# Causal attention with sign-split softmax and an FFN: projections of keys and queries at every second slot, values projected into unused score banks

### What is the reference?

```python
q = rotary(x @ W_Q + b_Q); k = rotary(x @ W_K + b_K); v = x @ W_V + b_V      # per head
scores = where(causal, q @ k.T / sqrt(128), 0)
max_v = max(abs(scores)); sgn = sign(scores)
attn_w = sgn * exp(sgn * scores - max_v)
attn = attn_w / (sum(abs(attn_w)) + 1e-6)
out = sum over heads of (attn @ v) @ W_O + b_O
```

### What was edited?

Key and query projections move to slots 7, 1, 3 and 5 (one slot earlier than before, except the last, which stays), so that they stand behind `weigh_values` in every odd slot; the first of a sequence is issued ahead of slot 0. They keep the bank `mb` for themselves. Value projections move to slots 0 and 6 and write the upper bank of one half of `sc`, which the tiles 0 to 3 leave unused; the scores of tiles 4 and 5 wait until VectorE has read it. VectorE's readers follow one slot behind, and so do the later stages. Two of the four slots of a pair of heads at which VectorE splits loaded weights move from 13 and 18 to 11 and 14. On ScalarE the copy of the weighed values (`z_high`) goes ahead of the copy of the values (`v_high`).

```diff
-PJ_SLOTS, VP_SLOTS = (0, 2, 4, 5), (6, 7)
-W_SPLIT_SLOTS = (9, 13, 18, 20)
+VP_SLOTS = (0, 6)
+W_SPLIT_SLOTS = (9, 11, 14, 20)
...
 def pj_at(slot, last):
-    if slot < 0 or slot % TILES not in PJ_SLOTS or (last and slot >= SLOTS - TILES):
+    at = slot + 1
+    if at < 0 or at % 2 or (last and at >= SLOTS - TILES):
         return None
-    head, c = slot // TILES + 1, PJ_SLOTS.index(slot % TILES)
+    head, c = at // TILES + 1, at % TILES // 2
     return 4 * head + c, head, c
...
+        def v_bank(slot):
+            return sc[:, 1 if slot % TILES == 0 else 0, 512:1024]
...
-            def project_v(n, ring, unit, bank=None):
-                if bank is None:
-                    wait_bank()
-                    bank = mb
+            def project_v(n, ring, unit, bank):
...
-                bank_user[0] = (vraw_ready, n + 1)
-            def scores(tile, it):
+            def scores(tile, it, last=False):
                 head, i = tile // TILES, tile % TILES
+                vp = vp_at(TILES * head + (0 if i == 5 else -2), last)
+                if i in (4, 5) and vp:
+                    pe.wait_ge(vraw_ready, it * ITER_VP + vp[0] + 1)
...
-                    project_v(it * ITER_VP + n, pair % 2, unit)
+                    project_v(it * ITER_VP + n, pair % 2, unit, v_bank(s))
...
                 bank_user[0] = (vraw_ready, b * BATCH_VP + 4)
+                project_qk(b * BATCH_PJ + 4, 0, 1, 0)
                 for s in range(FIRST_SLOT):
...
+                if s % 2 == 0 and s >= 4 and not (last and s - 4 >= SLOTS):
+                    z_high((s - 4) // 2, it)
                 vp = vp_at(s - 2, last)
                 if vp:
                     n, pair, unit = vp
                     v_high(it * ITER_VP + n, pair % 2, unit)
-                if s % 2 == 0 and s >= 4 and not (last and s - 4 >= SLOTS):
-                    z_high((s - 4) // 2, it)
...
-                    v_bias(it * ITER_VP + n, pair % 2)
+                    v_bias(it * ITER_VP + n, pair % 2, v_bank(s - 1))
```

More of the change, by code:

```diff
@@ L474, in slot @@
                 if not (last and s + 2 >= SLOTS):
-                    scores(s + 2, it)
+                    scores(s + 2, it, last)
                 if s % 2 == 0 and s >= 4 and not (last and s - 4 >= SLOTS):
@@ L551, in _ @@
                     it = b * ITERS + g
-                    bank_user[0] = (parts_done, it * ITER_PJ + pj_at(FIRST_SLOT - 1, False)[0] + 1)
+                    bank_user[0] = (parts_done, it * ITER_PJ + pj_at(FIRST_SLOT - 2, False)[0] + 1)
                     for s in range(FIRST_SLOT, FIRST_SLOT + SLOTS):
@@ L769, in rotate_parts, with v_bias @@
                     .then_inc(parts_done, 1)
-            def v_bias(n, ring, bank=None):
+            def v_bias(n, ring, bank):
                 dve.wait_ge(vp_ready, n + 1)
                 dve.wait_ge(v_lo, n + 1)
-                bank = mb if bank is None else bank
                 for j in range(2):
```

### What does the profiler show before the change?

The page is one execution under the profiler, slowest core; times in us unless marked ns, Lnnn a source line. Parts: engine busy times, 40 slices in busy tenths (PEclk is TensorE's granted clock), DMA queues, the critical chain, the costliest instruction groups (busy, mean ns, idle before and its releaser), DMA issues.

```text
span 2445.0 us, 50352 instructions
## 1 busy us (share of the span) xinstructions
PE 2213.8 (91%) x14352; PEld 1966.1 (80%) x14352; DVE 2092.7 (86%) x5192; ACT 1720.3 (70%) x3651; POOL 1667.0 (68%) x1592
## 2 busy tenths in 40 slices
PE   5999999988899999997979999999798999999978
PEld 4888888877688888887868888888687888888867
DVE  6999999985799999998579999999857999999984
ACT  3777877783577777787347777777735777777763
POOL 3777877771577777786257777777526777777742
PEclk8999999999899999999989999999898999999999
DMA  4121222221212212122021112212202221122221
GB/s 122 52 54 49 53 56 55 51 66 44 58 51 56 55 51 55 48 54 78 27 69 50 49 51 55 55 51 55 70 27 68 55 56 49 50 51 55 55 65 35
DMA packets 83770, 134.77 MB, mean 55 GB/s; under 512 B 11936, under 2 KB 29984, under 8 KB 83488
## 3 DMA queue, kind: packets, MB, share of 16 engines
q1 hardware_dynamic: 83488, 131.29, 20.0%
HBM read 59.94 MB, written 4.19 MB: 26 GB/s over the span
## 4 chain that ended last, share of the span: by engine, by line
PE 36%; issue 28%; DVE 16%; POOL 10%; ACT 8%; DMA 1%; DVEq 1%; POOLq 0%; ACTq 0%; SPq 0%
PE zp L382 14%; PE mb L382 12%; PE sc L382 5%; PE tp L441 4%; DVE e_sb L803 4%; POOL e_sb L1038 3%; POOL v_sb L1081 3%; DVE raw L768 2%; POOL sg L1020 2%; ACT sg L599 2%; ACT sg L610 2%; DVE wt L722 2%; POOL swp L1026 1%; ACT e_sb L605 1%; DVE den L814 1%
## 5 line engine op out<-in xcount | busy, mean ns | idle before, releaser
L1038 POOL TENSOR_TENSOR e_sb<-e_sb,sg 128x128 f32<-128x128 f32 (+7 forms) x512 | 703.9, 1375 | 219.2 <-ACT e_sb L605 217.1
L382 PE MATMUL sc<-qk 128*128 128x512 f32 (+2 forms) x2304 | 556.5, 368 | 17.0 <-DVE neg_max L809 9.9
L382 PE MATMUL zp<-wt,v_sb 128*128 128x256 f32 x3840 | 515.1, 287 | 19.1 <-DVE acc L829 17.0
L382 PEld LDWEIGHTS zp<-wt,v_sb 128*128 128x128 f32 x3840 | 494.9, 195 | 38.5 <-issue 24.4
L605 ACT ACTIVATE e_sb<-e_sb,neg_max 128x128 f32<-128x128 f32 (+7 forms) x512 | 396.8, 775 | 103.4 <-DVE neg_max L809 103.2
L722 DVE TENSOR_TENSOR wt<-tp,wt 128x512 fp32r<-128x512 f32 (+3 forms) x768 | 400.7, 549 | 61.2 <-ACT wt L582 56.0
L382 PEld LDWEIGHTS sc<-qk 128*128 128x128 f32 x2304 | 378.6, 191 | 71.2 <-issue 13.6
L803 DVE CUSTOM_DVE_ANT_0 e_sb<-sc,sg 128x128 f32<-128x128 f32 (+7 forms) x512 | 383.9, 750 | 47.7 <-POOL sg L1020 41.5
L582 ACT ACTIVATE wt<-tp 128x512 fp32r<-128x512 f32 (+3 forms) x768 | 346.9, 487 | 92.9 <-PE tp L441 85.7
L599 ACT ACTIVATE sg<-sc 128x128 bf16<-128x128 f32 (+7 forms) x512 | 334.0, 652 | 101.9 <-PE sc L382 101.5
L382 PE MATMUL mb<-xt,wqkv 128*128 128x512 f32 x1440 | 384.7, 403 | 19.2 <-DVE raw L768 14.9
(11 more groups left out here) (75 smaller groups left out, 2943.9 us busy)
## 6 DMA issues: line engine op xcount, KB each, us to landing
swp<-raw SPq DMA_DIRECT2D x512, 128.0 KB, 2.3
w_stage<-w_attn SPq DMA_DIRECT2D x136, 256.0 KB, 3.1
e_sb<-x SPq DMA_DIRECT2D x5, 1024.0 KB, 5.3
bias_sb<-biases SPq DMA_DIRECT2D x34, 130.0 KB, 2.5
acc<-x SPq DMA_DIRECT2D x4, 1024.0 KB, 5.5
out<-acc SPq DMA_DIRECT2D x8, 512.0 KB, 3.5
swp<-w_gu SPq DMA_DIRECT2D x8, 352.0 KB, 3.3
raw<-w_gu SPq DMA_DIRECT2D x8, 352.0 KB, 4.9
```

The lines of the kernel that those rows point to most:

```text
L382: last = nc.tensor.matmul(dst, stat[a], mov[c], start=start and n == 0, stop=stop and n == 2, skip_group_check=not check)
L1038: nc.gpsimd.tensor_tensor(e, e, sg_tile(tile), ALU.mult).then_inc(w_ready, 1)
```

### How long did it take before?

| | |
|---|---|
| median of 3 runs | 2447.68 us (2446.85 to 2448.57) |
| profiled execution | 2447.13 us, span 2445.0 us |
| TensorE matmul busy | 2213.8 us, 91% |
| VectorE busy | 2092.7 us, 86% |
| ScalarE busy | 1720.3 us, 70% |
| GpSimd busy | 1667.0 us, 68% |

### What happened to the run time?

The kernel now needs 1.1% more time.

The changed kernel takes 2474.65 us (median of 4 runs, 2473.59 to 2475.18) against 2447.26 us of the kernel before beside it: ratio 1.0112, 95% interval 1.0095 to 1.0130. It is slower by 27 us. The profiled execution has a span of 2472.9 us against 2445.0.

A forecast was written before the change was run, and what follows sets the result against it. The prediction took TensorE to set the pace in the attention slots, VectorE close behind, so only TensorE's idle time could be won: 2447.7 - 39 - 26 + 23, about 2405 us, between 2362 and 2452.

The forecast's parts named there:

- Both waits for the one bank go, -39.: Consecutive projections: TensorE's waits for VectorE to empty `mb`, 33.4 us behind rotation passes and 6.0 behind value bias, vanish: -39.
- A third of the wait for the low part is won, -26.: Output projection: of TensorE's 79.3 us wait for the weighed values' low part, a third goes as projections stand between: -26.
- New waits of 0.36 us a head, +23.: Even slots: rotation passes between low part and negated maximum, with moved splits beside, add 0.36 us a head: +23.
- The counter-case named in the prediction: Slots 2 and 4: 1.48 us passes delay next scores about 1 us a head, 64 us; about 2472; slower 0.22.

### Why was the prediction wrong?

The forecast was 2405 us, faster; measured are 2474.65 us against 2447.26, slower by 1.1%. The main cause, as far as the runs show it, is the move of the key and query projections to odd slots, by way of VectorE's queue: it brought new waits of TensorE for VectorE, 78.7 us, where 23 were forecast. VectorE reads each of them one slot later in two passes of 0.74 us, so these passes now stand in every even slot, ahead of what TensorE needs next: the low part of the softmax weights and the accumulation, which set its banks free. TensorE's wait for the first of these (the low weights) grew from 10.8 to 40.2 us, that for the accumulation from 17.0 to 66.3.

How much of this hangs on the passes is shown by two pairs of runs. With the values in the score banks and nothing else of the change the kernel took 2419.10 us, so the rest of the change costs 55.6. With VectorE's two passes cut to 8 of 512 columns the changed kernel fell by 49.8 us, the one with the value banks alone by 22.9: 27 of the 55.6 us come from where the passes stand. With VectorE's splits of loaded weights cut in the same way they fell by 69.6 and 59.4: 10 us come from where the splits stand. (Taken as ratios to the kernel before on the same chip, 29 and 12.) With thin passes the wait for the low weights is back at 10.5 us, so its growth is theirs; that for the accumulation stays at 68.6 with thin passes and halves, to 32.6, with thin splits, so what makes it is shown only in part.

The order is plain in two timelines of VectorE from slot 4 on. After (start us, us):

```profile
1032.10 0.42 DVE L727 TENSOR_TENSOR zt<-zp,zt 128x256 fp32r<-128x256 f32 x1
1032.44 0.74 DVE L772 SCALAR_TENSOR_TENSOR raw<-mb,bias_sb,sin_t 128x512 f32<-128x512 f32 x1
...
1033.10 0.74 DVE L773 SCALAR_TENSOR_TENSOR raw<-mb,bias_sb,cos_t 128x512 f32<-128x512 f32 x1
...
1033.88 0.68 DVE L727 TENSOR_TENSOR wt<-tp,wt 128x512 fp32r<-128x512 f32 x1
1034.48 0.87 DVE L833 SCALAR_TENSOR_TENSOR acc<-zp,rinv,acc 128x256 f32<-128x256 f32 x2
```

With the value banks alone:

```profile
1004.66 0.42 DVE L725 TENSOR_TENSOR zt<-zp,zt 128x256 fp32r<-128x256 f32 x1
...
1005.62 0.69 DVE L725 TENSOR_TENSOR wt<-tp,wt 128x512 fp32r<-128x512 f32 x1 [0.42 <-ACT wt L585]
1006.23 0.87 DVE L832 SCALAR_TENSOR_TENSOR acc<-zp,rinv,acc 128x256 f32<-128x256 f32 x2
...
1008.11 0.74 DVE L770 SCALAR_TENSOR_TENSOR raw<-mb,bias_sb,sin_t 128x512 f32<-128x512 f32 x1
```

From the low part to the accumulation 2.38 us pass after, with the passes between, and 1.57 us there, 0.42 of them idle, with the passes behind it, under the weighing of values.

Point by point:

- "Both waits for the one bank go, -39." Half right. The wait behind the rotation passes (33.4 us) vanished, but VectorE's reading of the values (it adds their bias) now holds the first projection of each sequence, 20.4 us where it was 6.0, so that the two waits together fell by 19.0. Issuing that projection later took most of the 20.4 us away and left the time at 2473.50 us.
- "A third of the wait for the low part is won, -26." The row fell by more, from 79.3 to 39.9 us, but the two waits behind it rose by twice what it lost.
- "New waits of 0.36 us a head, +23." This is the step that failed. The accumulation and the low weights added 49.3 + 29.4 = 78.7 us of waiting, more than three times as much. The forecast looked at what stands between the low part and the negated maximum that the next scores need. It said that VectorE's spare 2.7 us a head is not evenly spread, but it took the 0.36 us from no row, and the low weights and the accumulation, which VectorE makes late in its even slot and TensorE asks for first in the odd one, were not in the sum.
- The sum held TensorE's busy time for constant; it grew by 8.1 us. Together: from a forecast of -42 to the +28.4 of the rows are 70 us, of which the new waits make 56, the bank 20 and the busy time 8, while the low part gives 13 back.
- The counter-case named in the prediction, that the passes in even slots eat the gain, gave 2472 us. The direction was right and the passes are part of it, but the wait was another: the scores waited 9.9 us for the negated maximum before, and after no row is left for it. That the size fits is luck.

Away from the starts and ends of a sequence these waits eat most of the gain and no more: two heads there (pairs 17 to 25 of the query tiles) take 62.5 us with the value banks alone, 63.3 to 63.4 after and 63.7 before. What makes the kernel slower than before lies in single places, and the largest is a stall. In slots 26 to 32 of each sequence a shift of 0.3 us lets VectorE's split of loaded weights begin just behind a GpSimd product, and it takes 1.29 us instead of 0.46, and the next operations likewise; TensorE idles 2.4 us, its granted clock is then 0.66 over 5 us, and the pairs from slot 24 to 36 take 22 us longer over the four sequences. Putting ScalarE's copy of the values first again, in three of four places, removed 16 of them: the split took 0.63 us and the kernel 2459.07 us. So 16 of the 27 us by which the change is slower go with ScalarE's new order, which the prediction did not weigh. They are not to be added to the 27 us of the passes: of those, too, about 20 lie in these same pairs, and taking either away removes most of the stall.

What stays open: with thin passes 28.6 us, and with thin splits 45, still lie between the changed kernel and the one with the value banks alone, in good part at the starts of sequences (6 and 12 us) and in pairs 26 to 48 (13 and 18 us). No run cuts passes and splits at once, and none moves the projections into the odd slots with everything else as before: where they were moved on top of the value banks (2578.68 us), value and key projections fell into one slot, so that the 160 us it lost are not a price of the move.

### What carries over to other kernels?

An engine's spare time counts only where it lies: before moving work from one slot to another, list what the next engine asks for first behind it, here the accumulation that frees a bank, and not only the wait that is to be removed. Moves that look like one idea should be priced apart: the banks alone were worth 31 us, and the rest of the change lost 56. Where two engines wait for each other every slot, a wait that is taken away can come back as the next one in the same queue (here one fell by 39.4 us and the two behind it rose by 78.7), so the sum of the waits for that engine is the thing to forecast.

### What did the runs show of the hardware?

- Cutting a split from 512 to 8 columns hardly shortened some of them. In the plan with the value banks alone (mean ns behind the busy time):

```profile
L790 DVE CAST wo<-w_stage 128x8 fp32r<-128x8 f32 x32 | 39.2, 1225 | 0.0
...
L790 DVE CAST wqkv<-w_stage 128x8 fp32r<-128x8 f32 x96 | 24.1, 251 | 0.0
```

With 512 columns, in the same plan and then after:

```profile
L790 DVE CAST wo<-w_stage 128x512 fp32r<-128x512 f32 x34 | 47.9, 1409 | 1.1 <-DMA w_stage<-w_attn 1.1
```

```profile
L791 DVE CAST wo<-w_stage 128x512 fp32r<-128x512 f32 x34 | 14.2, 418 | 0.9 <-DMA w_stage<-w_attn 0.9
```

The cast of `wo` takes 1225 ns with 8 columns, and 1409 ns with 512 in the same plan; after, where it stands elsewhere against GpSimd, 418 ns with 512. So where it stands matters far more than how wide it is. The lock of the ports that the Trainium skill describes ("SBUF — State Buffer", "Who interferes with whom") fits, but no run here shows the lock by itself.
- A tiny VectorE operation can be among the dear ones: `den`, two columns, has a mean of 414 ns after and 363 before, with a shortest of about 150.
- TensorE's busy time is no constant of the work: for the same 14352 matmuls it was 2199.1 us with the value banks alone and 2265.4 with the projections moved on top of that, at mean granted clocks of 0.973 and 0.957. The clock is not all of it: the kernel before took 2213.8 us at 0.975.
